# Batch 0's first two down products placed among batch 1's gate and up products

## The chip, the cores and the metric

The kernel runs on one core of one Trainium2 chip. The metric is the time that the device takes for one execution, in microseconds (us). Each kernel is timed in several runs, and the median is compared. The engines are named as the profile names them: PE is TensorE (matmuls; PEld its weight loads), DVE is VectorE, ACT is ScalarE, POOL is GpSimd, SP is SyncE, which issues DMAs here.

## The reference

A decoder layer on `x` of 2 batches x 512 rows x 512 columns: causal self-attention, cross-attention to a context of 1024 rows with int8-like weights and rows, and a feed-forward block. The change lies in the feed-forward block alone:

```
def bit_linear(x, w):            # rows of x to integers of 8 bits, w to -1, 0, 1, each with a scale
    qx = x + jax.lax.stop_gradient(activation_quant(x) - x)
    qw = w + jax.lax.stop_gradient(weight_quant(w) - w)
    return jnp.einsum('bsh,oh->bso', qx, qw)
h = jax.nn.silu(bit_linear(x, w_gate)) * bit_linear(x, w_up)     # 512 -> 2048 columns
h = rms_norm(h, ln_weight)
return bit_linear(h, w_down)                                     # 2048 -> 512 columns
x = x + _L0_ffn_ref(_layernorm(x, axis=-1), ...)
```

For every row of `h` two numbers are needed before its down product: the sum of squares (for `rms_norm`) and the largest magnitude of the weighted row (for the 8-bit scale).

## The kernel before, in words

The last part of the kernel is `tail_block` (L1771). Rows come in 8 tiles of 128; tiles 0 to 3 are batch 0, tiles 4 to 7 are batch 1. The gate and up products are cut into STEPS = 32 steps. Step i makes 512 of the 2048 hidden columns (number j) of one tile t; steps 0 to 15 are batch 0, steps 16 to 31 batch 1, and within a batch the four tiles follow each other inside each j. So the four tiles of batch 1 get their last columns in steps 28 to 31.

One step is a chain over four engines. PE: `product(i)` (L1872), 4 gate matmuls into `gate_bank` and 4 up matmuls into `up_bank`; two buffers of each, so the gate matmuls of step i wait for `silu(i-2)` and the up matmuls for `hidden(i-2)`. ACT: `silu(i)` (L1960, L1965) from the gate bank, and one step later `square(i-1)` (L1968, L1973), which sums the squares. DVE: `hidden(i)` (L2068, L2072), silu times up. POOL: `weight(i)` (L2025, L2030), times `ln_weight`, after the square. DVE's `maximum` (L2075, L2079) takes four tiles of one j at once after their weights; `maximum(31)` is the last.

When a batch's 16 steps are through, DVE makes its row scales: `square_total` (L2082), `hidden_root` (L2088, with a power taken by POOL between) and `hidden_scales` (L2094), which releases `h_inv`. Only then can the tiles of that batch be rounded: ACT's `round_hidden(t, hf)` (L1975, the instruction is recorded at the helper's L987) in two halves, DVE's `integers(t, hf)` (L2107, at L992) to bf16, PE's `transpose_hidden(t)` (L1891, L1900) in two groups of 8, and the evacuation of the first half by ACT (L1980, L1984) and of the second by DVE (L2115, L2119). `down(t)` (L1904, L1913) is 16 matmuls of 512 columns into one of two `out_bank` buffers, and DVE's `add(t)` (L2122, L2124) scales it into `x`; SP then stores that tile (L1841).

Each engine runs its own list in the order written. Where what stands is set by dictionaries keyed by step: batch 0's rounding, integers and transposes (tiles 0, 1, 2) stand behind steps 21 to 31 (`HID_ROUND`, `HID_INT`, `HID_TR`). After the steps PE's list is down 0, down 1, transpose 3, down 2, transpose 4, down 3, transpose 5, and so on to down 7. DVE's list after the steps is square_total(1), maximum(31), add 0, hidden_root(1), evacuate 3, hidden_scales(1), add 1, then for t = 2 to 7: integers and evacuation of t+2, add t.

Of the kernel before, what the change touches and what calls it, by code (L numbers as in the profile page):

```python
# [27 lines left out]
NT = R // P  # L28
# [1742 lines left out]
def tail_block(k, O, ff, rw, out):  # L1771
# [17 lines left out]
    with ExitStack() as c:  # L1789
# [28 lines left out]
        HID_ROUND = {21: (0, 0), 22: (0, 1), 23: (1, 0), 24: (1, 1), 26: (2, 0), 27: (2, 1), 29: (3, 0), 30: (3, 1)}  # L1818
        HID_INT = {22: (0, 0), 23: (0, 1), 24: (1, 0), 25: (1, 1), 27: (2, 0), 28: (2, 1), 30: (3, 0), 31: (3, 1)}
        HID_TR = {25: 0, 28: 1, 31: 2}  # L1820
        ROUND_OUT = {0: TB + 2, 1: TB + 3}
        OUT_TR = {1: TB + 2, 2: TB + 3}
        OUT_EV = {2: TB + 2, 3: TB + 3}
# [21 lines left out]
        def _(pe):  # L1845
# [17 lines left out]
            def transpose_rows(t):  # L1863
                pe.wait_ge(s["y_int"], t + 1)
                pe.wait_ge(s["ev"], rows_turn(t) - 1)
                rows = out_rows(O, t)
                for q in range(KC):
                    row = rows[:, q // 2, q % 2, :] if t < TB else y[:, t, q * P:q * P + P]
                    last = nc.tensor.transpose(p_t[t % 2][:, q * P:q * P + P], row, k.ident[:, :])  # L1869
                last.then_inc(s["tr"], 1)  # L1870
# [20 lines left out]
            def transpose_hidden(t):  # L1891
                for hf, read in enumerate(("h_eva", "h_evv")):
                    pe.wait_ge(s["h_int"], 2 * t + hf + 1)
                    if t == 0:
                        pe.wait_ge(s["ev"], 2 * NT - 1 + hf)
                    else:
                        pe.wait_ge(s[read], t)
                    b16 = p_t[hf][:, :].bitcast(BF16)
                    for n in range(8):
                        last = nc.tensor.transpose(b16[:, n * P:n * P + P],  # L1900
                                                   hq[:, t % TB, (8 * hf + n) * P:(8 * hf + n + 1) * P], k.ident16[:, :])
                    last.then_inc(s["h_tr"], 1)

            def down(t):  # L1904
                pe.wait_ge(s["h_eva"], t + 1)
                pe.wait_ge(s["h_evv"], t + 1)
                if t == 0:
                    pe.wait_ge(ff.s_down, KC * 16)
                    pe.wait_ge(s["o_t1"], NT)
                elif t >= 2:  # L1910
                    pe.wait_ge(s["done"], t - 1)
                for n in range(FC):
                    last = nc.tensor.matmul(p_o[t % 2][:, :], hT[:, t % TB, n, :], wdT[:, n, :], start=n == 0,  # L1913
                                            stop=n == FC - 1)
                last.then_inc(s["down"], 1)
# [7 lines left out]
            for i in range(STEPS):  # L1923
# [5 lines left out]
                for t in ROWS.get(i, ()):  # L1929
                    transpose_rows(t)  # L1930
                if i in HID_TR:
                    transpose_hidden(HID_TR[i])
            for t in range(NT):
                down(t)
                if 3 <= t + 2 < NT:
                    transpose_hidden(t + 2)

        @block.scalar
        def _(act):
# [5 lines left out]
            def round_out(t):  # L1945
                act.wait_ge(s["o_inv"], 2)
                rows = out_rows(O, t)
                round_product(nc, rows, soinv[:, t:t + 1], rows, k).then_inc(s["o_int"], 1)
# [19 lines left out]
            def square(i):  # L1968
                j, t = split(i)
                act.wait_ge(s["hid"], i + 1)  # L1970
                if i:
                    act.wait_ge(s["ssq"], i)
                nc.scalar.activation(sq, H[:, j, t, :], ACT.Square, accum_out=ssq4[:, t, j:j + 1]).then_inc(s["ssq"], 1)  # L1973

            def round_hidden(t, hf):  # L1975
                act.wait_ge(s["h_inv"], t // TB + 1)
                half = H[:, 2 * hf:2 * hf + 2, t, :]
                round_product(nc, half, inv[:, t:t + 1], half, k).then_inc(s["round"], 1)

            def evacuate_hidden(t):  # L1980
                act.wait_ge(s["h_tr"], 2 * t + 1)
                if t >= TB:
                    act.wait_ge(s["down"], t - TB + 1)
                nc.scalar.activation(hT[:, t % TB, 0:8, :].rearrange("p n c -> p (n c)"), p_t[0][:, :].bitcast(BF16),  # L1984
                                     ACT.Copy).then_inc(s["h_eva"], 1)
# [5 lines left out]
            for i in range(STEPS):  # L1991
                silu(i)
                if i:
                    square(i - 1)
                if i in ROUND_OUT:
                    round_out(ROUND_OUT[i])
                if i in OUT_EV:
# [5 lines left out]
                if i in HID_ROUND:  # L2003
                    round_hidden(*HID_ROUND[i])
                if i in HID_TR:
                    evacuate_hidden(HID_TR[i])
            square(STEPS - 1)
# [48 lines left out]
        def _(dve):  # L2056
            chain = Chain(dve, k.s_rows, k.row_steps)

            def dequantise_out(t):
                dve.wait_ge(s["o_mm"], t + 1)  # L2060
                nc.vector.scalar_tensor_tensor(t1[:, t % 4, :], p_o[t % 2][:, :], so[:, t:t + 1], k.swo[:, :], ALU.mult,
                                               ALU.mult).then_inc(s["o_t1"], 1)

            def row_maximum(t):
                dve.wait_ge(s["y_there"], t + 1)
                chain.step(nc.vector.tensor_reduce(xs[:, t:t + 1], y[:, t, :], AX.X, ALU.max, apply_absolute_value=True))

            def hidden(i):  # L2068
                j, t = split(i)
                dve.wait_ge(s["up"], i + 1)  # L2070
                dve.wait_ge(s["silu"], i + 1)
                nc.vector.scalar_tensor_tensor(H[:, j, t, :], p_u[i % 2][:, :], scu[:, t:t + 1], gs[:, i % 2, :],  # L2072
                                               ALU.mult, ALU.mult).then_inc(s["hid"], 1)

            def maximum(i):  # L2075
                j, t = split(i)
                tiles = slice(t + 1 - TB, t + 1)
                dve.wait_ge(s["z"], i + 1)
                chain.step(nc.vector.tensor_reduce(amax8[:, tiles, j:j + 1].rearrange("p t a -> p (t a)"),  # L2079
                                                   H[:, j, tiles, :], AX.X, ALU.max, apply_absolute_value=True))  # L2080

            def square_total(b):  # L2082
                tiles = slice(b * TB, b * TB + TB)
                dve.wait_ge(s["ssq"], (b + 1) * HALF)
                chain.link(nc.vector.tensor_reduce(ssq[:, tiles], ssq4[:, tiles, :], AX.X, ALU.add))
                nc.vector.tensor_scalar(ssq[:, tiles], ssq[:, tiles], FF * RMS_EPS, None, ALU.add).then_inc(s["total"], 1)
# [28 lines left out]
            def evacuate_hidden(t):  # L2115
                dve.wait_ge(s["h_tr"], 2 * t + 2)
                if t >= TB:
                    dve.wait_ge(s["down"], t - TB + 1)
                nc.vector.tensor_copy(hT[:, t % TB, 8:16, :].rearrange("p n c -> p (n c)"),  # L2119
                                      p_t[1][:, :].bitcast(BF16)).then_inc(s["h_evv"], 1)  # L2120

            def add(t):  # L2122
                dve.wait_ge(s["down"], t + 1)
                nc.vector.scalar_tensor_tensor(X[:, t, :], p_o[t % 2][:, :], scd[:, t:t + 1], X[:, t, :],  # L2124
                                               ALU.mult, ALU.add).then_inc(s["done"], 1)
# [10 lines left out]
            for i in range(STEPS):  # L2136
                hidden(i)
                if i in DEQUANT:
                    dequantise_out(DEQUANT[i])
                if i in STATS:  # L2140
                    rw.statistics(dve, chain, STATS[i])
                if i == VARIANCES:
                    rw.variances(chain, 1)
                if i == NORMED:
                    rw.norm_scales(dve, chain, 1)
                for t in ROW_MAX.get(i, ()):
                    row_maximum(t)
                if i == SCALES:
                    for part in range(3):
                        rw.row_scales(dve, chain, 1, part)  # L2150
                if i in MAXIMA:
                    maximum(MAXIMA[i])
                if i == HALF + 1:
                    square_total(0)
                if i == HALF + 2:
                    hidden_root(0)
                if i == HALF + 3:
                    hidden_scales(0)
                if i in HID_INT:
                    integers(*HID_INT[i])  # L2160
                if i in HID_TR:
                    evacuate_hidden(HID_TR[i])
            square_total(1)
            maximum(STEPS - 1)
            add(0)
            hidden_root(1)
            evacuate_hidden(3)
            hidden_scales(1)
            add(1)
            for t in range(2, NT):  # L2170
                if t + 2 < NT:
                    integers(t + 2, 0)
# [81 lines left out]
```

## Time and profile before

| what | us |
|---|---|
| median of 3 runs | 1022.06 |
| lowest and highest run | 1021.43, 1022.07 |
| the profiled execution's own time | 1021.23 |
| its span (first to last instruction) | 1019.2 |
| PE busy over the span | 918.9 |
| DVE busy | 710.0 |
| ACT busy | 587.8 |
| POOL busy | 310.2 |

The profile records every instruction of one execution; times in its rows count from the start of the span. `tail_block` is the stretch from 902.8 us on; the part that the change touches begins at about 971 us. Ends of matmuls are modelled and pipelined, so a group's stated length is a little longer than the time to the start of the group behind it; spacing from start to start is the better duration.

### The profile page before, as it was taken

The page shows a single profiled execution, that of the slowest core. Times are in us where ns is not written, and L with a number is a line of the kernel's source. Part 1 is how long each engine was busy: PE and PEld are TensorE (multiplying, and loading weights), DVE is VectorE, ACT ScalarE, POOL GpSimd, SP SyncE. Part 2 cuts the span into 40 slices and gives each one's busy share as a digit, 9 for nine tenths or more (in the row PEclk, how much of TensorE's full clock was granted, in tenths as well). Part 3 has the DMA queues.
Part 4 walks back from the last instruction along what each step waited for, and adds up shares of the span by engine and source line. Part 5 has one row for each costly group of instructions (what it writes and reads, how often), then busy time and mean ns, then how long its engine had stood idle before and what let it go on. Part 6 is the DMA issues. An engine that isn't in the chain of part 4 may idle for free. (4 is left out here: it accounts for less than half of the span.)

```text
span 1019.2 us, 17037 instructions
## 1 busy us (share of the span) xinstructions
PE 918.9 (90%) x5600; PEld 678.1 (67%) x5614; DVE 710.0 (70%) x1607; ACT 587.8 (58%) x1192; POOL 310.2 (30%) x224
## 2 busy tenths in 40 slices
PE   6988877798999899989998559999999999978898
PEld 5866665586888788878877436666666666643444
DVE  3422653687776776767685568888888889766894
ACT  3337231455444544545452357887888888767774
POOL 0013000000000000000000117889888989527740
PEclk9999878998999999999999878999999999989999
DMA  5798642102000210011000499877698652068001
GB/s 181 261 397 314 218 117 83 42 1 63 22 11 1 62 31 0 21 41 31 0 11 1 97 334 244 213 187 174 186 258 199 162 165 64 1 129 161 1 12 73
DMA packets 94292, 116.36 MB, mean 114 GB/s; under 512 B 32672, under 2 KB 61984, under 8 KB 94112
## 3 DMA queue, kind: packets, MB, share of 16 engines
q1 hardware_dynamic: 84640, 82.67, 30.1%
q0 software_dynamic: 9024, 31.99, 9.5%
q10 hardware_dynamic: 576, 1.05, 0.4%
q8 instruction: 28, 0.46, 0.2%
q14 instruction: 24, 0.20, 0.1%
HBM read 83.18 MB, written 26.21 MB: 107 GB/s over the span
## 5 line engine op out<-in xcount | busy, mean ns | idle before, releaser
L1566 DVE CUSTOM_DVE_ANT_0 xprobs<-xscore,mask_half 128x1024 f32<-128x1024 f32 x128 | 155.1, 1214 | 6.2 <-PE xscore L1408 5.9
L1143 POOL TENSOR_SCALAR norm<-norm,row_inv_scale 128x512 f32<-128x512 f32 x8 | 5.4, 690 | 483.1 <-DVE row_inv_scale L1190 483.1
L1489 ACT ACTIVATE xprobs<-xprobs,xneg_max 128x1024 f32<-128x1024 f32 x128 | 146.2, 1142 | 2.2 <-DVE xneg_max L1566 2.2
L1421 PE MATMUL xtrans<-identity,xprobs 128*128 128x128 f32 x1024 | 135.5, 276 | 3.1 <-ACT xprobs L1489 1.1
L1421 PEld LDWEIGHTS xtrans<-identity,xprobs 128*128 128x128 f32 x1024 | 118.9, 142 | 24.9 <-ACT xprobs L1489 7.2
L808 ACT ACTIVATE probsT_hi<-trans_bank 128x128 fp32r<-128x128 f32 (+3 forms) x128 | 55.2, 431 | 133.7 <-PE trans_bank L726 74.9
L1577 DVE COPY xprobsT<-xtrans 128x512 f32<-128x512 f32 x128 | 88.4, 691 | 40.6 <-issue 22.7
L1500 ACT ACTIVATE xprobsT<-xtrans 128x512 f32<-128x512 f32 x128 | 76.4, 597 | 57.2 <-PE xtrans L1421 55.7
L1408 PE MATMUL xscore<-packed_k,packed_q 128*128 128x512 f32 x256 | 98.1, 468 | 9.3 <-PEq L1042 8.1
L798 ACT ACTIVATE probs<-probs,neg_max 128x512 f32<-128x512 f32 (+3 forms) x128 | 71.8, 561 | 44.3 <-DVE neg_max L895 41.5
L1360 POOL TENSOR_SCALAR ffn_weight_rows<-ffn_weight_rows 128x1024 f32<-128x1024 f32 x24 | 87.4, 3642 | 2.2
L86 PE MATMUL proj_bank<-normT_hi,qk_weights_hi 128*128 128x512 f32 x160 | 66.7, 417 | 20.4 <-DVE qk_weights_lo L854 20.4
L1408 PEld LDWEIGHTS xscore<-packed_k,packed_q 128*128 128x128 f32 x256 | 40.6, 199 | 63.5 <-issue 55.5
L1437 PE MATMUL xout_bank<-xprobsT,quad_v 128*32 128x256 f32 x1024 | 81.8, 391 | 0.9 <-DVE xprobsT L1577 0.9
L901 DVE RECIPROCAL inv_denominator<-denominator 128x1 f32<-128x1 f32 x128 | 20.3, 159 | 84.6 <-PE score_bank L88 73.2
L1363 POOL TENSOR_SCALAR ffn_weight_ternary<-ffn_weight_rows 128x1024 bf16<-128x1024 f32 x24 | 66.6, 2774 | 24.6 <-DMA ternary_wg<-ffn_weight_ternary 10.3
L914 DVE TENSOR_TENSOR probsT_lo<-trans_bank,probsT_hi 128x128 fp32r<-128x128 f32 (+3 forms) x128 | 62.0, 485 | 12.4 <-ACT probsT_hi L808 10.8
L88 PE MATMUL proj_bank<-normT_hi,qk_weights_lo 128*128 128x512 f32 x160 | 65.4, 409 | 0.0
L87 PE MATMUL proj_bank<-normT_lo,qk_weights_hi 128*128 128x512 f32 x160 | 65.1, 407 | 0.0
L895 DVE CUSTOM_DVE_ANT_0 probs<-score_bank,causal 128x512 f32<-128x512 f32 (+3 forms) x128 | 60.5, 472 | 3.4 <-PE score_bank L88 3.1
L726 PE MATMUL trans_bank<-identity,probs 128*128 128x128 f32 x320 | 56.0, 273 | 0.7 <-DVE probsT_lo L914 0.6
L86 PE MATMUL proj_bank<-o_weights_hi,attn_outT_hi 128*128 128x512 f32 x128 | 51.6, 403 | 4.8 <-DVE x L934 3.4
(250 smaller groups left out, 2163.4 us busy)
## 6 DMA issues: line engine op xcount, KB each, us to landing
packed_k<-keys_split SPq DMA_DIRECT2D x32, 512.0 KB, 12.9
packed_q<-queries_split SPq DMA_DIRECT2D x28, 256.0 KB, 6.6
keys_split<-key_hi SPq DMA_DIRECT2D x16, 256.0 KB, 4.7
keys_split<-key_lo SPq DMA_DIRECT2D x16, 256.0 KB, 6.0
ctx_rows<-in_wg POOLq DMA_DIRECT2D x8, 512.0 KB, 9.4
ctx_rows<-in_wu POOLq DMA_DIRECT2D x8, 512.0 KB, 7.0
values_scratch<-value_out SPq DMA_DIRECT2D x16, 256.0 KB, 2.3
ctx_rows<-in_wd POOLq DMA_DIRECT2D x8, 512.0 KB, 7.6
```

The costliest lines, as they stand in the source:

```text
L86: nc.tensor.matmul(out, stat_hi, mov_hi, start=start, stop=False)
L88: return nc.tensor.matmul(out, stat_lo, mov_hi, start=False, stop=stop)
L798: nc.scalar.activation(sl, sl, ACT.Exp, bias=nmax[:, h % 2, i:i + 1], scale=-1.0, accum_out=den[:, h % 2, i:i + 1]).then_inc(s["exp_done"], 1)
L1360: chain.link(nc.gpsimd.tensor_scalar(w, w, -ROUND, 1.0, ALU.add, ALU.min))
L1363: chain.link(nc.gpsimd.tensor_scalar(wtern[:, :], w, -1.0, None, ALU.max))
L1408: last = nc.tensor.matmul(p_s[i % 2][:, n * 512:n * 512 + 512], qp[qq][:, h, q0:q0 + P], kp[qq][:, h, n * 512:n * 512 + 512], start=True, ...
L1421: last = nc.tensor.transpose(p_t[hp][:, h2, t * P:t * P + P], S[u % 2][:, (2 * hp + h2) * HT + t, lb * P:lb * P + P], k.ident[:, :])
L1437: last = nc.tensor.matmul(p_o[u % 2][32 * h:32 * h + 32, 0, :], vp[qq][:, lb, 32 * h:32 * h + 32], PT[:, lb % 4, h, :], start=lb == 0, sto ...
L1489: nc.scalar.activation(sl, sl, ACT.Exp, bias=nmax[:, u % 2, i:i + 1], scale=-1.0, accum_out=den[:, u % 2, i:i + 1]).then_inc(s["exp"], 1)
L1500: nc.scalar.activation(PT[:, lb % 4, 0:2, :], p_t[0][:, :, :], ACT.Copy).then_inc(s["ev_a"], 1)
L1566: nc.vector.tensor_tensor_reduce(S[u % 2][:, i, :], p_s[i % 2][:, :], mask[UNITS[u][1]][:, i % HT, :], -1.0, BIG, ALU.add, ALU.min, nmax[: ...
L1577: nc.vector.tensor_copy(PT[:, lb % 4, 2:4, :], p_t[1][:, :, :]).then_inc(s["ev_v"], 1)
```

## The change

PE gets down 0 behind step 27 and down 1 behind step 30, and transpose 3 directly behind the last step. DVE gets add 0 behind step 29 and add 1 behind step 31. ACT's, POOL's and SP's lists stay as they are, and so does every instruction: nothing is added or removed.

```
+        DOWN, ADD = {27: 0, 30: 1}, {29: 0, 31: 1}
...
         @block.tensor
                 if i in HID_TR:
                     transpose_hidden(HID_TR[i])
-            for t in range(NT):
+                if i in DOWN:
+                    down(DOWN[i])
+            transpose_hidden(3)
+            for t in range(2, NT):
                 down(t)
-                if 3 <= t + 2 < NT:
+                if t + 2 < NT:
                     transpose_hidden(t + 2)
...
         @block.vector
                 if i in HID_TR:
                     evacuate_hidden(HID_TR[i])
+                if i in ADD:
+                    add(ADD[i])
             square_total(1)
             maximum(STEPS - 1)
-            add(0)
             hidden_root(1)
             evacuate_hidden(3)
             hidden_scales(1)
-            add(1)
```

## Rows read from the trace of the kernel before

**Rows 1.** Windows: stretch, its length, busy time per engine (instructions), PE clock, DMA, GB/s
```profile
970.00:980.00 10.00, 9.28 (x54) 4.28 (x54) 9.74 (x11) 10.00 (x18) 6.25 (x5) 1.00 0.01 2
...
1000.00:1010.00 10.00, 9.89 (x74) 5.63 (x74) 6.43 (x10) 7.48 (x7) 0.00 (x0) 1.00 0.14 52
```

**Rows 2.** Chain that ended last, 984 to 1000 us: start, length, what
```profile
984.03 0.66 DVE ffn_hidden L2072
...
993.33 1.24 ACT ffn_hidden L987
...
995.34 0.62 PE transpose_bank L1900 x8
995.96 3.45 PE out_bank L1913 x16
```

**Rows 3.** Timeline of PE, 970 to 996 us; in brackets idle before and releaser
```profile
970.99 1.03 PE L1887 MATMUL up_bank<-ffn_weightsT,norm_intT 128*128 128x512 bf16 x4
971.85 1.03 PE L1881 MATMUL gate_bank<-ffn_weightsT,norm_intT 128*128 128x512 bf16 x4
...
979.80 1.04 PE L1887 MATMUL up_bank<-ffn_weightsT,norm_intT 128*128 128x512 bf16 x4 [0.28 <-DVE ffn_hidden L2072]
980.67 1.06 PE L1900 MATMUL transpose_bank<-identity,hidden_int 128*128 128x128 bf16 x16
...
989.96 3.61 PE L1913 MATMUL out_bank<-ffn_weightsT,hidden_intT 128*128 128x512 bf16 x15 [0.44 <-DVE x L2124]
994.21 0.62 PE L1900 MATMUL transpose_bank<-identity,hidden_int 128*128 128x128 bf16 x8 [0.63 <-DVE hidden_int L992]
995.34 0.62 PE L1900 MATMUL transpose_bank<-identity,hidden_int 128*128 128x128 bf16 x8 [0.51 <-DVE hidden_int L992]
```

**Rows 4.** Timeline of ACT: silu 31, square 30, evacuation 2
```profile
982.02 0.68 ACT L1965 ACTIVATE xattn_out<-gate_bank,gate_scale 128x512 f32<-128x512 f32 x1
982.59 0.63 ACT L1973 ACTIVATE xattn_out<-ffn_hidden 128x512 f32<-128x512 f32 x1
...
983.20 1.02 ACT L1984 ACTIVATE hidden_intT<-transpose_bank 128x1024 bf16<-128x1024 bf16 x1
```

**Rows 5.** Timeline of DVE, 971 to 991 us
```profile
971.64 0.68 DVE L2119 COPY hidden_intT<-transpose_bank 128x1024 bf16<-128x1024 bf16 x1
...
983.95 0.74 DVE L2072 SCALAR_TENSOR_TENSOR ffn_hidden<-up_bank,up_scale,xattn_out 128x512 f32<-128x512 f32 x1
984.61 1.10 DVE L992 TENSOR_SCALAR hidden_int<-ffn_hidden 128x1024 bf16<-128x1024 f32 x1
985.63 0.68 DVE L2119 COPY hidden_intT<-transpose_bank 128x1024 bf16<-128x1024 bf16 x1
986.23 0.15 DVE L2085 TENSOR_REDUCE sum_squares<-square_sums 128x4 f32<-128x16 f32 x1
...
986.87 2.29 DVE L2079 TENSOR_REDUCE hid_max<-ffn_hidden 128x4 f32<-128x2048 f32 x1
989.08 0.74 DVE L2124 SCALAR_TENSOR_TENSOR x<-out_bank,down_scale,x 128x512 f32<-128x512 f32 x1
```

**Rows 6.** Tile `hidden_int`, 955 to 1012 us: duration ns min/median/max
```profile
L992 DVE TENSOR_SCALAR hidden_int<-ffn_hidden x16: 675/694/1726, 965.2 to 1007.6; 128x1024 bf16<-128x1024 f32 x16
```

**Rows 7.** Line 2030, 955 to 990 us: duration ns min/median/max
```profile
L2030 POOL TENSOR_TENSOR ffn_hidden<-ffn_hidden,ln_weight x14: 1267/1277/1774, 954.3 to 985.5; 128x512 f32<-128x512 f32 x14
```

**Rows 8.** PE idle elsewhere in the kernel: timeline of PE, three restarts
```profile
439.58 0.50 PE L86 MATMUL proj_bank<-normT_hi,qk_weights_hi 128*128 128x512 f32 x1 [3.07 <-DVE qk_weights_lo L854]
...
902.78 1.94 PE L1851 MATMUL transpose_bank<-identity,xattn_out 128*128 128x128 f32 x8 [2.88 <-PEq L1273]
...
942.49 1.33 PE L1869 MATMUL transpose_bank<-identity,ffn_hidden 128*128 128x128 f32 x8 [1.72 <-POOL ffn_hidden L2023]
```

**Rows 9.** Windows, PE alone: length, busy (instructions), granted clock, DMA share, GB/s
```profile
440.00:441.00 1.00, 1.00 (x4) 0.57 0.72 204
...
443.00:445.00 2.00, 2.00 (x10) 0.86 0.00 0
...
907.00:908.00 1.00, 1.00 (x4) 0.62 1.17 200
```

More of the change, by code:

```diff
@@ L1820, in tail_block @@
         HID_TR = {25: 0, 28: 1, 31: 2}
+        DOWN, ADD = {27: 0, 30: 1}, {29: 0, 31: 1}
         ROUND_OUT = {0: TB + 2, 1: TB + 3}
@@ L1932, in _ @@
                     transpose_hidden(HID_TR[i])
-            for t in range(NT):
+                if i in DOWN:
+                    down(DOWN[i])
+            transpose_hidden(3)
+            for t in range(2, NT):
                 down(t)
-                if 3 <= t + 2 < NT:
+                if t + 2 < NT:
                     transpose_hidden(t + 2)
@@ L2162, in _ @@
                     evacuate_hidden(HID_TR[i])
+                if i in ADD:
+                    add(ADD[i])
             square_total(1)
             maximum(STEPS - 1)
-            add(0)
             hidden_root(1)
@@ L2168, in _ @@
             hidden_scales(1)
-            add(1)
             for t in range(2, NT):
```

## The prediction

> **What bounds the kernel now.** I read the windows first, then the chain that ended last, then the timelines of PE, ACT and DVE side by side. The windows show what paces each stretch [rows 1]. From 970 to 980 us ACT is busy for 10.00 of 10 us: in these steps the rounding of batch 0 makes ACT the pace, and PE, at 9.28, is only slightly less full. From 1000 us on PE is the pace (9.89 of 10). Between them lies the one place that matters, and the chain shows it [rows 2]: it does not run through PE's down products there, but from `hidden(31)` at 984.03 over DVE's maximum and scales to ACT's rounding at 993.33, DVE's integers, and back to PE with the second half of transpose 4 at 995.34; from 995.96 on it is PE work, down 3 first. So before 995 us the end is set by when batch 1's scales are ready, and `hidden(31)` starts that; behind 995 us it is set by how much PE work is left, and that work (downs 3 to 7, transposes 5 to 7) is the same in both kernels, since down 2 already fits into the wait. The reader should see that downs 0, 1 and 2 were **cover**: they ran while the scales were made. PE's own idle there was small, 0.44 + 0.63 + 0.51 = 1.6 us [rows 3].
>
> **The change, part by part.**
>
> Durations, start to start: a gate or up group takes 971.85 - 970.99 = 0.86 us, which I carry as 0.87; a down product 3.45 [rows 2, 3]; a transpose of a tile about 0.9: the row of 16 gives 1.06 with its pipelined end, against 1.03 for a group whose spacing is 0.86 [rows 3]; I carry 0.45 for each half.
>
> Down 0 moved behind step 27. It needs the evacuation of tile 0, whose DVE half runs from 971.64 for 0.68 us, to 972.32 [rows 5]. PE would otherwise start the gate group of step 28 at 971.85 [rows 3]. So it first waits 0.5 us (a new wait, and the gate of 28 is queued behind it), then computes to 972.4 + 3.45 = 975.8.
>
> From there PE is full: 8 groups (steps 28 to 31) at 0.87, transpose 1 at 0.9 and down 1 at 3.45. The up group of step 31 ends at 975.8 + 7.0 + 0.9 + 3.45 = 987.1. Before, it ended at 979.80 + 0.87 = 980.7 [rows 3]. PE reaches this point **6.4 us later**; the two downs are 6.9, the wait 0.5, and the small gaps in PE's steps, 980.67 - 971.85 - 7.9 = 0.9 us, are used up.
>
> How much of it is slack? Before, silu 31 ran at 982.02 [rows 4], although its gate group was through when PE came to wait for the up banks at about 979.5 [rows 3]: PE was 2.5 us ahead of ACT. `hidden(31)` ran at 983.95 [rows 5], 3.3 us behind the end of its up group. That lead is all the cover the moved work has; two downs are twice as much. Now `hidden(31)` starts at about 987.15, **3.2 us later**.
>
> From `hidden(31)` to `h_inv`. Two paths lead to `maximum(31)`. Through ACT and POOL: the gate of 31 ends at 986.2, silu 31 (0.57) and square 30 (0.61) run to 987.4 [rows 4], evacuation 2 waits for the first half of transpose 2 (987.1 + 0.45) and takes 0.9 to 1.0 [rows 4], so square 31 starts at 988.5 and not right behind `hidden(31)`; with 0.7 for it and 1.28 for POOL's weight [rows 7] the maximum can start at 990.6. Through DVE's own queue: `hidden` 0.66, integers 1.0, evacuation 0.6, the moved add 1 0.66, `square_total` 0.64 [each by the spacing in rows 5; the add's 0.74 leads the next instruction by 0.65], 987.15 + 3.56 = 990.7. So `maximum(31)` starts at 990.7 instead of 986.87, 3.8 us later. Add 0 no longer stands behind it, which gives back 0.65. The moved adds thus cost nothing on balance: one goes into this stretch and one goes out. That gives **+3.15 at the scales**.
>
> The one open size is the integers beside POOL. The median of this instruction is 0.69 us, the longest 1.73 [rows 6]; the one at 984.61 held DVE 1.02 [rows 5]. In the new timing it starts at 987.8, just after POOL's weight 30 has begun, and has to stand nearly all of that out, so 1.5 is likelier than 1.0. Bounds: 0.69 (-0.3 against before) and 1.73 (+0.7). I take +0.4, the value for an overlap that begins where POOL's begins, and hence **+3.5 at the scales**, with 2.8 and 4.3 as ends. The Trainium skill, "GPSIMD Engine Reference", "1. Specifications",, says that GpSimd shares its SBUF interfaces with VectorE's instructions in a two-port mode. The short and long integers in the trace agree with that. With this one at 0.69 us, POOL being free, the sum would be 0.7 lower.
>
> Behind the scales ACT rounds tile 4, DVE makes integers, PE transposes: the same instructions as before, so the second half of transpose 4 goes from 995.34 to 998.8, and the rest of PE's list follows it. **First term: +3.5 us.** No DMA is moved in its queue: SP's stores of tiles 0 and 1 merely go out earlier, DMA is at 0.01 in the window of the steps [rows 1], and the last store hangs on add 7.
>
> **Second term: the clock.** What did PE do while it waited? Before it had downs 0, 1 and 2. Now transpose 3 waits for evacuation 2 and ends at about 990.3, down 2 runs to 993.8, and transpose 4's first half, 994.21 before, comes at 997.7. PE stands idle for **3.9 us**, where its longest idle in this stretch was 0.63. Two restarts elsewhere in the kernel show what follows: after an idle of 3.07 us and after one of 2.88 us [rows 8] the granted clock went to 0.50 [rows 9], that is 1.2 GHz rather than 2.4; the restart after 1.72 us [rows 8] came in a stretch of full clock. At 0.50 each matmul takes twice its time. A window's mean gives the share of it that was low, (1 - mean)/0.5: in the first case the clock fell at about 440.1 and rose at about 443.6, 3.4 us, all of it in PE's new work; in the second it was low from the restart at 902.78 to about 907.8, 5.0 us. Of that, about 1.1 us falls beside waits for tile 4's integers, where PE is not the pace. What is left costs half its length: (3.4 - 1.1)/2 = 1.2 to (5.0 - 1.1)/2 = 2.0. Since PE restarts here with two short bursts, as in the second case, I take **+1.7**. Lower end 0 (no drop), upper end 2.5, if a low stretch of 5.0 us lies wholly on the path. The Trainium skill ("TensorE: Matmul & The Clock Gate", "Why this matters for your kernels") tells authors to leave no idle gaps of some microseconds between matmul bursts, since the clock then falls to its half. By that rule the drop is certain here and the sum stays 5.2; were it wrong for this gap, the sum would be 3.5. The trace agrees with it in the two cases above, and it speaks against this change.
>
> **Sum.** +3.5 + 1.7 = +5.2 us. Against the profiled execution's own 1021.23 that is 1026.4; that execution lies 0.8 below the median, so on the scale of the median 1022.06 I predict **1027.3 us**. A measurement of this kernel can tell about 0.2% (2.0 us) from no change.
>
> **The rivals.**
>
> Rival A, scales late but clock kept (chance 0.20). The idle does not lower the clock. For it: the gap of 1.72 us passed without loss [rows 8]. Against: both gaps near 3 us lost it, and 3.9 is longer. Time: +2.8 to +4.3, 1025.6 with +3.5.
>
> Rival B, the other side: the moved downs fill PE's gaps (0.03 faster). If PE were the pace throughout, the end would move by the idle that is filled: about 0.9 us in steps 28 to 31 and 1.6 us behind them [rows 3], less the new wait of 0.5, so -2.0 us and 1020.0. It decides from the point where `h_inv` comes by the time PE has finished down 2. For it: PE is at 9.3 and 9.9 of 10 on both sides [rows 1]. Against: `hidden(31)` hangs on the up group that now stands behind both downs, and the chain that ended last runs through it [rows 2]; it would need 6.9 us of lead where 2.5 to 3.3 are shown.
>
> Rival C, no change (0.04): ACT's and DVE's queues hide more of PE's delay than I allow, for instance if `hidden(31)` moved under 2 us. Against: the lead of 3.3 us before `hidden(31)` is all that those queues hold, and it is spent already.
>
> Rival D, costlier (0.03): a second low stretch of the clock, of 5.0 us again, follows the first, for 2.5 more: +7.7, 1029.8.
>
> That the change doesn't do what it says (down 0 stuck for its weights or bank) I exclude in size: DMA is idle by 970 us and `out_bank` was last used in the first steps, so the only wait is the 0.5 above.
>
> **How the numbers follow.** My forecast (scales late, clock lowered) has 0.70. All of A, D and the forecast are slower by over 2.0 us: 0.93 less a hundredth for A's low edge, 0.92. Within 0.2%: 0.05. Faster: 0.03. The range runs from +3.0 (no clock term, the first term 0.5 below what I take) to +7.1 (4.3 and 2.5, both upper ends, and 0.3 for the execution's scatter): 1025.1 to 1029.2.
>
> **What would show it.** Down 0 at about 972.4 and down 1 at about 982 us; `hidden(31)` at 987; add 1 ahead of `square_total`; the second half of transpose 4 near 998.8 or a little later; one idle of PE of 3 to 4.5 us in front of transpose 4's first half; a granted clock near 0.5 for some us from there; five downs and three transposes behind, taking as long as before except for that. If `hidden(31)` stands before 985.5, the first term is wrong; if the windows from 996 to 1004 show a clock of 1.00, the second is; if the chain that ended last runs through downs before 995 us, rival B holds.

## The result, and the profile after

The changed kernel takes 1028.43 us, the median of 13 runs (1025.55 to 1031.69); the kernel before, on the same chip in between, 1023.36 us, the median of 13 (1021.43 to 1028.47). The two medians differ by 5.07 us. The ratio worked out from all the runs is 1.0043, with a 95% interval of 1.0027 to 1.0059: slower by 4.4 us, between 2.8 and 6.0.

The scatter of single executions is larger than the effect, and most of it arises ahead of the change: in the ten profiles of this study tile 0 is evacuated by DVE between 967.39 and 980.70 us. The profiled execution after has its own time of 1028.91 us and a span of 1027.1, 7.9 more than before. There the evacuation of tile 0 starts at 974.33 where it was 971.64 [rows 5], ahead of the first moved instruction; 2.7 us of the 7.9 thus have nothing to do with the change. So every time below is also given as a **stretch**: from the start of that evacuation to the end of add 7, DVE's last instruction. Before it is 1016.70 - 971.64 = 45.06 us, after 1024.63 - 974.33 = 50.30: **+5.24 us**, inside the interval of the runs. Where an edit doesn't reach, such spacings agree between the profiles to 0.02 us.

Windows of the profile after, all engines (stretch, length, busy time and instructions of PE, PEld, DVE, ACT, POOL, then PE clock, DMA share, GB/s), which answer to [rows 1]:

```profile
970.00:980.00 10.00, 9.59 (x57) 4.71 (x56) 9.12 (x10) 8.43 (x16) 5.09 (x4) 1.00 0.01 2
980.00:990.00 10.00, 10.00 (x63) 5.10 (x61) 7.78 (x8) 7.53 (x14) 3.83 (x3) 1.00 0.07 26
990.00:1000.00 10.00, 5.53 (x48) 3.10 (x45) 8.54 (x19) 4.67 (x8) 3.56 (x3) 1.00 0.09 29
1000.00:1010.00 10.00, 9.03 (x57) 4.68 (x58) 5.09 (x8) 6.25 (x7) 0.00 (x0) 0.83 0.07 26
```

ACT was full in the steps and is no longer (8.43, 7.53): PE has become the pace there, at 10.00 from 980 to 990. In the stretch that follows PE has half its work (5.53 of 10), and behind that the clock is down to 0.83 on average.

The timeline of PE after, which answers to [rows 3]:

```profile
973.67 1.03 PE L1888 MATMUL up_bank<-ffn_weightsT,norm_intT 128*128 128x512 bf16 x4
975.11 3.61 PE L1914 MATMUL out_bank<-ffn_weightsT,hidden_intT 128*128 128x512 bf16 x16 [0.41 <-issue]
978.56 1.03 PE L1882 MATMUL gate_bank<-ffn_weightsT,norm_intT 128*128 128x512 bf16 x4
...
984.63 3.62 PE L1914 MATMUL out_bank<-ffn_weightsT,hidden_intT 128*128 128x512 bf16 x16
...
988.95 1.03 PE L1888 MATMUL up_bank<-ffn_weightsT,norm_intT 128*128 128x512 bf16 x4
...
993.53 3.62 PE L1914 MATMUL out_bank<-ffn_weightsT,hidden_intT 128*128 128x512 bf16 x16
1000.46 0.62 PE L1901 MATMUL transpose_bank<-identity,hidden_int 128*128 128x128 bf16 x8 [3.32 <-DVE hidden_int L992]
1001.59 0.62 PE L1901 MATMUL transpose_bank<-identity,hidden_int 128*128 128x128 bf16 x8 [0.51 <-DVE hidden_int L992]
1002.05 5.30 PE L1914 MATMUL out_bank<-ffn_weightsT,hidden_intT 128*128 128x512 bf16 x16
1007.19 1.06 PE L1901 MATMUL transpose_bank<-identity,hidden_int 128*128 128x128 bf16 x16
```

Read it from top to bottom: down 0 with its new wait of 0.41 us (the profile names no releaser, but DVE's evacuation of tile 0, on which down 0 waits, ends at 975.01); down 1 at 984.63; the up group of step 31 at 988.95; down 2; then an idle of 3.32 us; and down 3 in 5.14 us from start to start, where it took 3.45. The windows of PE alone show why (length, busy, clock, DMA share, GB/s):

```profile
1001.00:1003.00 2.00, 1.49 (x14) 0.88 0.00 0
1003.00:1005.00 2.00, 2.00 (x7) 0.50 0.27 103
1005.00:1007.00 2.00, 2.00 (x9) 0.77 0.08 28
1007.00:1009.00 2.00, 2.00 (x23) 1.00 0.00 0
```

The granted clock was at 0.50 (1.2 instead of 2.4 GHz) for some 3.4 us: 0.5 + 2.0 + 0.9, each by (1 - mean)/0.5. The chain that ended last, after (start, length, what), against [rows 2]:

```profile
975.11 3.61 PE out_bank L1914 x16
...
984.79 3.45 PE out_bank L1914 x16
988.25 0.86 PE gate_bank L1882 x4
989.11 0.88 PE up_bank L1888 x4
989.99 0.02 issue
990.01 0.75 DVE ffn_hidden L2076
990.76 1.57 DVE hidden_int L992
992.33 0.60 DVE hidden_intT L2123
992.93 0.66 DVE x L2128
...
993.87 1.14 DVE hid_max L2083
...
999.58 1.24 ACT ffn_hidden L987
...
1001.59 0.62 PE transpose_bank L1901 x8
1002.21 5.14 PE out_bank L1914 x16
```

Before, this chain came from DVE's own queue to `hidden(31)`:

```profile
983.35 0.68 DVE hidden_int L992
```

Now it comes from PE, with both moved downs in it (975.11 and 984.79). From `hidden(31)` on it takes the same way as before, over the integers, the maximum, the scales and ACT's rounding.

### The profile page after: what moved, and what is told of

Same layout as the page of the kernel before. It is cut to its first block and busy times, and to the rows that moved or that the text cites. A ratio compares the mean times of both kernels' runs of the same rounds, so it can differ in the third digit from the quotient of the medians.

```text
span 1027.1 us, 17051 instructions
## 1 busy us (share of the span) xinstructions
PE 921.8 (90%) x5614; PEld 676.7 (66%) x5614; DVE 710.6 (69%) x1607; ACT 588.3 (57%) x1192; POOL 309.6 (30%) x224
```

## The experiments

In all of them the times in us are counted from the start of tile 0's evacuation, unless they are rows of a profile.

| kernel | hidden(31) | maximum(31) | down_scale | PE idle ahead of transpose 4 | down 3 takes | stretch | ratio of runs to before (95%) |
|---|---|---|---|---|---|---|---|
| before | 12.31 | 15.23 | 20.60 | 0.63 | 3.45 | 45.06 | 1 |
| changed | 15.68 | 19.45 | 24.16 | 3.32 | 5.14 | 50.30 | 1.0043 (1.0027 to 1.0059) |
| fill14 | 15.69 | 19.46 | 24.16 | 0.29 | 3.45 | 48.62 | 1.0038 (1.0017 to 1.0059) |
| fill5 | 15.69 | 19.46 | 24.16 | 2.23 | 5.14 | 50.31 | one execution |
| extra27_30 | 15.68 | 19.17 | 26.17 | 0.34 | 3.46 | 50.62 | 1.0043 (1.0022 to 1.0065) |
| down0_at27 | 14.48 | 17.40 | 22.11 | 3.03 | 4.63 | 48.12 | 1.0026 (1.0008 to 1.0043) |
| add1_late | 15.68 | 19.16 | 23.87 | 3.03 | 5.14 | 50.02 | one execution |
| down0_at30 | 12.31 | 16.01 | 20.71 | 1.80 | 5.14 | 46.85 | 1.0009 (0.9986 to 1.0032) |
| sooner | 12.31 | 15.23 | 19.94 | 0.79 | 3.46 | 44.39 | 0.9978 (0.9959 to 0.9997) |
| sooner_max | 11.47 | 14.77 | 19.72 | 0.58 | 3.45 | 44.18 | 0.9986 (0.9969 to 1.0003) |

"Takes" is the time from the start of down 3 to the start of the transpose behind it.

**Is the second term the clock? fill14 and fill5.** The changed kernel with n idle matmuls (their result is read by nobody) between down 2 and transpose 4:

```
+            def filler(n):
+                pe.wait_ge(s["silu"], STEPS)
+                for m in range(n):
+                    nc.tensor.matmul(p_g[0][:, :], hT[:, 2, m, :], wdT[:, m, :], start=m == 0, stop=m == n - 1)
...
                 down(t)
+                if t == 2:
+                    filler(14)      # fill5: filler(5)
                 if t + 2 < NT:
```

> The changed kernel with 14 more matmuls of 512 columns (about 3.0 us) on PE between down 2 and transpose 4, into gate bank 0, which nobody reads: the output is the reference's, and only PE's idle of 3.3 us is filled. Measured from the start of tile 0's evacuation on DVE to the end of add 7: 45.1 us before, 50.3 changed. Theory (late scales +3.5, lowered clock +1.7): the clock stays at 1.00, down 3 takes 3.45 instead of 5.14 us, and the stretch is 48.6 us, 1.7 below the changed kernel, ratio to before about 1.003. Rival (all of the rise is late scales, the clock falls for another reason, such as the phase of the regulator): down 3 stays near 5.1 and the stretch near 50.3. Rival (PE's work sets the end): more work makes it 53.3.

> As fill14, but 5 matmuls (1.1 us), so that PE still idles for about 2.2 us. Theory as before leaves open whether 2.2 us are enough to lower the clock: 48.6 us for the stretch if not, up to 50.3 if so.

PE's timeline in fill14:

```profile
1003.36 3.19 PE L1921 MATMUL gate_bank<-ffn_weightsT,hidden_intT 128*128 128x512 bf16 x14
1006.83 0.62 PE L1901 MATMUL transpose_bank<-identity,hidden_int 128*128 128x128 bf16 x8 [0.29 <-DVE hidden_int L992]
1007.96 0.62 PE L1901 MATMUL transpose_bank<-identity,hidden_int 128*128 128x128 bf16 x8 [0.51 <-DVE hidden_int L992]
1008.42 3.62 PE L1914 MATMUL out_bank<-ffn_weightsT,hidden_intT 128*128 128x512 bf16 x16
```

And the window over it:

```profile
1008.00:1012.00 4.00, 4.00 (x27) 1.00 0.17 66
```

With 3 us more work PE ends 1.68 us sooner: the scales come at the same 24.16, the clock stays at 1.00, and the stretch is 48.62. So of the change's 5.24 us **3.56 are late scales and 1.68 are the clock**. 3.56 us would be a ratio of 1.0035, and the runs give 1.0038; their interval also holds the changed kernel's 1.0043, so it is the stretch, of one profiled execution each, that separates the two. In fill5 an idle of 2.23 us is left:

```profile
994.40 1.24 PE L1921 MATMUL gate_bank<-ffn_weightsT,hidden_intT 128*128 128x512 bf16 x5
997.87 0.62 PE L1901 MATMUL transpose_bank<-identity,hidden_int 128*128 128x128 bf16 x8 [2.23 <-DVE hidden_int L992]
...
999.46 5.30 PE L1914 MATMUL out_bank<-ffn_weightsT,hidden_intT 128*128 128x512 bf16 x16
```

```profile
1000.00:1002.00 2.00, 2.00 (x6) 0.50 0.06 23
```

The clock fell behind it as in the changed kernel. The rival that the clock falls for another reason, by chance of the moment, is not excluded by one execution of fill14 alone. But the ten profiles side by side speak against it: in all five with an idle of 1.80 us or more ahead of transpose 4 the clock fell to 0.50 within some 2 us of its end, and in none of the five with 0.79 us or less.

**Is the first term PE's delay in the steps? extra27_30.** The kernel before, and besides it 16 idle matmuls each behind steps 27 and 30:

```
+            def idle_products(t):
+                pe.wait_ge(s["h_eva"], t + 1)
+                pe.wait_ge(s["h_evv"], t + 1)
...
+                for n in range(FC):
+                    nc.tensor.matmul(p_o[t % 2][:, :], hT[:, t % TB, n, :], wdT[:, n, :], start=n == 0,
+                                     stop=n == FC - 1)
...
                     transpose_hidden(HID_TR[i])
+                if i in {27: 0, 30: 1}:
+                    idle_products({27: 0, 30: 1}[i])
```

> The kernel before, with downs 0 and 1 where they were, and besides 16 idle matmuls each behind steps 27 and 30 (same operands, same bank, same waits as the moved downs; overwritten later): no computation is changed. It delays PE in the steps as the change does and leaves the downs as cover for the scales. Theory: hidden(31) 3.2 to 3.4 us late against tile 0's evacuation, the scales about 3 us late, PE without an idle over 1.5 us and so at clock 1.00; the stretch is 45.1 + 3.5 to 4.3 = 48.6 to 49.4 us (PE's own list, 6.9 us longer, ends about when the scales do). Rival (PE's work sets the end): +6.9, 52.0. Rival (slack in ACT and DVE hides it): under 46.5.

`hidden(31)` is late by 3.37 us exactly as in the changed kernel, so that part is PE's delay alone: no add was moved here. The scales were expected about 3 us late and are 5.57 late; the stretch, 50.62, is 1.2 us above the range that I gave, and the clock has no part in it (1.00). DVE's timeline shows what I had left out:

```profile
994.67 0.74 DVE L2136 SCALAR_TENSOR_TENSOR x<-out_bank,down_scale,x 128x512 f32<-128x512 f32 x1
995.33 0.15 DVE L1765 TENSOR_TENSOR newton<-rstd 128x4 f32<-128x4 f32 x1
...
997.73 0.69 DVE L2131 COPY hidden_intT<-transpose_bank 128x1024 bf16<-128x1024 bf16 x1 [1.65 <-PE transpose_bank L1900]
```

The evacuation of tile 3 stands between the Newton step (the last part of `hidden_root`) and the scales in DVE's list, and waits 1.65 us for transpose 3, which on PE stands behind downs 0 and 1. So with the downs kept as cover and PE late, PE's list reaches into the scales by another door. PE's own list would have ended hardly sooner: down 2 started at 997.46 and ran for 3.46, to 1000.9, with transpose 4 at 1001.42.

**Do both moved downs cost alike? down0_at27 and down0_at30.** Down 0 alone, with down 1 and add 1 where they were:

```
-        DOWN, ADD = {27: 0, 30: 1}, {29: 0, 31: 1}
+        DOWN, ADD = {27: 0}, {29: 0}        # down0_at30: {30: 0}, {31: 0}
...
+            down(1)
             transpose_hidden(3)
...
             hidden_scales(1)
+            add(1)
```

> Half of the change: down 0 behind step 27 and add 0 behind step 29, down 1 and add 1 as before. Carried through by the spacings of the rows: PE is 3.0 to 3.5 us late at step 31, its lead over ACT of 2.5 to 3.3 us hides most, hidden(31) comes 1.5 to 2 us late, add 0 is out of the scales' way (-0.65), the scales come 1.0 to 1.4 us late; PE idles 2.9 us ahead of transpose 4. Theory: the stretch is 46.1 to 46.5 us with the clock kept, up to 48 with it lowered. Rival (each moved down costs the same): half of 5.2, 47.7 with the clock at 1.00. Rival (filling PE's gaps gains): under 45.

> Down 0 alone, behind step 30, add 0 behind step 31. PE's lead over ACT at the end of the steps is 2.5 us and over DVE 3.3, so one down product of 3.45 is nearly hidden. Theory: hidden(31) within 0.5 us of the kernel before (12.31 after the evacuation), down_scale at 20.6 to 21.4, PE idle of 1.9 us ahead of transpose 4; end at 45.1 to 45.9 with the clock kept, and up to 1.3 more if 1.9 us are enough to lower it (2.2 were in fill5). Rival (any moved down costs some 2.6): 47.7.

At 27 `hidden(31)` is 2.17 us late and the scales 1.51, both a little over what I expected (1.5 to 2, and 1.0 to 1.4), and the clock is lowered ahead of down 3, which takes 4.63. The second half of transpose 4 is slow too (its row has 1.04 where others have 0.62):

```profile
995.88 0.62 PE L1901 MATMUL transpose_bank<-identity,hidden_int 128*128 128x128 bf16 x8 [3.03 <-DVE hidden_int L992]
997.01 1.04 PE L1901 MATMUL transpose_bank<-identity,hidden_int 128*128 128x128 bf16 x8 [0.51 <-DVE hidden_int L992]
997.84 4.79 PE L1914 MATMUL out_bank<-ffn_weightsT,hidden_intT 128*128 128x512 bf16 x16
```

The stretch of 48.12 (expected up to 48) is 1.51 + 1.55 over before; the 1.55 is what is left beside the scales. It is 2.2 under the changed kernel: the second down costs 2.05 us at the scales (24.16 - 22.11), the first 1.51, because PE's lead hides part of the first. At 30, `hidden(31)` isn't late at all (12.31), and the scales are 0.11 late. Yet the stretch is 46.85, 1.79 longer, and nearly all of that is the clock, which fell behind an idle of only 1.80 us and cost 1.68 where I had allowed up to 1.3:

```profile
994.63 0.62 PE L1901 MATMUL transpose_bank<-identity,hidden_int 128*128 128x128 bf16 x8 [1.80 <-DVE hidden_int L992]
...
996.22 5.30 PE L1914 MATMUL out_bank<-ffn_weightsT,hidden_intT 128*128 128x512 bf16 x16
```

```profile
998.00:1000.00 2.00, 2.00 (x6) 0.53 0.35 131
```

This is the purest form of the second term: as far as the scales go, this down product could be moved almost for free, but at its old place it had filled PE's wait, and without it the clock fell. It is read from one profiled execution; the runs (1.0009, 0.9986 to 1.0032) can't tell this kernel from the one before.

**Do the moved adds cost nothing? add1_late.** The changed kernel, add 1 behind the scales:

```
-        DOWN, ADD = {27: 0, 30: 1}, {29: 0, 31: 1}
+        DOWN, ADD = {27: 0, 30: 1}, {29: 0}
...
             hidden_scales(1)
+            add(1)
```

> The changed kernel with add 1 back behind the scales (add 0 stays behind step 29), so that neither add stands between the last integers of batch 0 and the scales. From the start of tile 0's evacuation: changed kernel, down_scale at 24.16 us, end at 50.30. Theory (DVE's queue sets the start of maximum 31): the scales come 0.66 sooner, down_scale at 23.5, end at 49.65 with the clock lowered as before. Rival (square 31 and POOL's weight set it): 23.9 to 24.16, end 50.0 to 50.3.

The rival holds: 0.29 us sooner, not 0.66. POOL's timeline and DVE's:

```profile
985.23 1.29 POOL L2034 TENSOR_TENSOR ffn_hidden<-ffn_hidden,ln_weight 128x512 f32<-128x512 f32 x1 [0.38 <-ACT xattn_out L1977]
```

```profile
986.11 0.44 DVE L2090 TENSOR_SCALAR sum_squares<-sum_squares 128x4 f32<-128x4 f32 x1
986.55 2.29 DVE L2083 TENSOR_REDUCE hid_max<-ffn_hidden 128x4 f32<-128x2048 f32 x1
```

POOL's last weight ends at 986.52 and the maximum starts at 986.55: with the add gone, ACT and POOL set it. They are ready only 0.29 us before DVE's queue was in the changed kernel. The last part of `square_total`, beside POOL's weight, takes 0.44 us here, as it did before the change [rows 5], where POOL's last weight ended at 986.83 and the maximum started at 986.87.

**If the scales set the end, what shortens it? sooner and sooner_max.** The kernel before, with down 2 written to gate bank 0, which is free once silu 31 is through, so that it waits for no add and add 0 can go behind the scales; sooner_max also has `30: 27` of `MAXIMA` as `29: 27`:

```
             def down(t):
+                out = p_g[0] if t == 2 else p_o[t % 2]
...
-                elif t >= 2:
+                elif t == 2:
+                    pe.wait_ge(s["silu"], STEPS)
+                elif t > 2:
                     pe.wait_ge(s["done"], t - 1)
...
             maximum(STEPS - 1)
-            add(0)
...
             hidden_scales(1)
+            add(0)
             add(1)
```

> The kernel before with the scales' chain made shorter instead: down 2 writes gate bank 0 and waits for no add, so add 0 can go behind the scales, together with add 1. The computation is the same. Theory (the scales set the end up to transpose 4, and PE still has downs 0 to 2 as cover): down_scale 0.66 sooner, at 19.95, end at 44.4 us against 45.06; ratio about 0.9994, below what the runs can tell, so the stretch decides. Rival (PE's work sets the end already): 45.06.

> As sooner, with maximum 27 behind step 29 instead of step 30, so that hidden(31) doesn't wait behind it. Theory: hidden(31) 0.7 to 1.3 us sooner, down_scale at 19.2 to 19.6, end at 43.7 to 44.1 us, unless maximum 27 holds hidden(30) so long that PE or ACT stop for it: then 44.4 or more. Rival: no change against sooner.

The row behind the maximum of step 31 in sooner is the Newton step itself, with no add between:

```profile
991.09 2.29 DVE L2082 TENSOR_REDUCE hid_max<-ffn_hidden 128x4 f32<-128x2048 f32 x1
993.29 0.15 DVE L1765 TENSOR_TENSOR newton<-rstd 128x4 f32<-128x4 f32 x1
```

The scales come 0.66 us sooner and the end 0.67: what is taken off this chain comes off the end one to one, in the direction opposite to the change. sooner_max brings `hidden(31)` 0.84 sooner, of which 0.22 reach the scales, short of the 0.4 to 0.7 expected, and the stretch is 44.18, 0.88 under before. The rest of the 0.84 is lost in two places. The integers behind `hidden(31)` now take 1.40 us and not 1.02, beside a weight of POOL that had begun 0.35 us before them. And the evacuation of tile 3 now waits for transpose 3, behind downs 0 and 1, as in extra27_30:

```profile
993.95 0.69 DVE L2122 COPY hidden_intT<-transpose_bank 128x1024 bf16<-128x1024 bf16 x1 [0.27 <-PE transpose_bank L1900]
```

So the cover has an end: once the scales come this much sooner, the two downs stand in their way. The runs' ratios, 0.9978 and 0.9986, agree with that direction, though the second interval holds 1; stretches of -0.67 and -0.88 us are 0.9993 and 0.9991, within their intervals, and the runs alone couldn't tell these two kernels apart. By the stretch both are shorter than the kernel before and the changed one.

## Why the prediction was right

I predicted +5.2 us; the stretch has +5.24, the runs +4.4 (2.8 to 6.0). The median of 1028.43 lies 1.1 above my 1027.3 because the kernel before, run beside it, had itself gone up, from 1022.06 to 1023.36. The two terms are right in kind and in size, but that +5.2 meets 5.24 so closely is in part luck, since errors inside both terms cancelled. Step by step, before and after counted from the same evacuation:

- **Down 0 and its new wait.** 0.41 us against 0.5.
- **PE's delay at step 31.** Its up group ends (start + 0.87) at 15.49 against 9.03 before: 6.46 later, predicted 6.4.
- **The lead that hides it.** `hidden(31)` is 3.37 late, predicted 3.2. down0_at30 bears the lead out from the other side: one down product at the end of the steps made `hidden(31)` not late at all.
- **`hidden(31)` to the scales.** At `down_scale` it is +3.56, predicted +3.5, and here small errors cancelled. `hidden(31)` is 0.17 later than I had it. The integers took 1.58 us and not 1.02, 0.56 more where I had allowed 0.4; for an overlap that begins where POOL's begins, the integers at 970.00 in the kernel before already had 1.73. Against that, `square_total` took 0.26 us where I had carried 0.64 from [rows 5]: that row's 0.44 stood beside POOL's last weight, and now POOL is through by then and it takes 0.17. So the maximum starts 4.22 us late, predicted 3.8 + 0.4, and the loss of add 0 behind it gives back 0.66. "One add in, one out" was right in sum. But the add that went in is worth only 0.29, since ACT and POOL end that close to DVE's queue (I had 990.6 against 990.7 + 0.4).
- **The integers beside POOL.** POOL's weight 30 had just begun when the integers started, as predicted:

```profile
990.52 1.27 POOL L2034 TENSOR_TENSOR ffn_hidden<-ffn_hidden,ln_weight 128x512 f32<-128x512 f32 x1 [3.31 <-ACT xattn_out L1977]
```

```profile
990.68 1.65 DVE L992 TENSOR_SCALAR hidden_int<-ffn_hidden 128x1024 bf16<-128x1024 f32 x1
...
993.70 0.17 DVE L2090 TENSOR_SCALAR sum_squares<-sum_squares 128x4 f32<-128x4 f32 x1
```

  The Trainium skill, "GPSIMD Engine Reference", "1. Specifications", has the two engines share SBUF interfaces, with contention for VectorE's instructions in a two-port mode. The trace agrees as to the length: 1.65 us here, 0.69 where POOL is silent. Which mode this instruction ran in, no row says.
- **The clock.** Predicted +1.7, measured 1.68 by fill14. The idle was 3.32 us, predicted 3.9: down 2 began 0.5 later than I had put it, because transpose 3 waited for both evacuations of tile 2 (0.76 and 0.85 us), the second of which stood behind the long integers. For the size I had leaned on the second of my two earlier restarts (5.0 us at half clock), but the low stretch measured 3.4, as in the first, and began only at about 1002.5, inside down 3, so that all of it lay on the path: 3.4/2 = 1.7. I had taken a longer stretch and deducted 1.1 us for waits; that the two errors cancelled is luck. The Trainium skill, "TensorE: Matmul & The Clock Gate", "Why this matters for your kernels", warns of idle gaps of some microseconds between matmul bursts. The trace agrees at 3.32 us; but the clock fell behind gaps of 2.23 and 1.80 us too.
- **Rival A** (clock kept) is refuted for this kernel and is what fill14 makes of it: 48.62. **Rival B** (filling PE's gaps gains) failed on the lead, as argued. The sign that I had set for it was badly drawn, though: the chain that ended last does run through downs before 995 us (975.11 and 984.79), and yet the stretch is 5.24 us longer. These downs stand ahead of `hidden(31)` and delay it; only downs between `hidden(31)` and transpose 4 would have spoken for B. **Rival C** fails with `hidden(31)`, which moved by 3.37 us and not by under 2, and **rival D** since the clock stayed at 1.00 from 1007 us to the end of PE's work. My support for A, the gap of 1.72 us that lost nothing [rows 8], was weak: 1.80 us in down0_at30 lost all of 1.68.

## What to carry to other kernels

Work that an engine does while it waits for something else costs nothing where it is, as long as the wait is longer than the work. In this kernel, moving it to where PE was a few us ahead of the pace cost what exceeded the lead, and the wait that it left behind lowered TensorE's clock besides. Before moving work "to a better place", look for what the chain of waits runs through at its old place: if it isn't that work, the work is cover, and the thing to shorten is the chain (here add 0 between the last maximum and the scales, and maximum 27 ahead of the last `hidden`, -0.7 to -0.9 us by the stretch). Where the effect is smaller than the runs' scatter, count from an instruction just ahead of the change to the end.

## What the runs showed of the hardware

Behind an idle of 1.80 us ahead of transpose 4 the granted clock went to 0.50, and so it did behind those of 2.23, 3.03 and 3.32 us, while 1.72 us at another place [rows 8] had no such fall behind it. In all five kernels with such an idle the low stretch comes to 3.4 us, by (1 - mean)/0.5. In four of them, with an idle of 1.80 to 3.32 us, all of it fell on down 3, which took 5.14 instead of 3.45 us. In the fifth, down0_at27 with 3.03 us, it came a little earlier and fell in part on the transposes: down 3 took 4.63. In these five the length of the idle didn't set the price. What decides between 1.72 and 1.80 us whether the clock falls these runs don't settle, since what PE did around those gaps differs as well.

DVE's integers and POOL's weight lengthen each other by who begins first. In the kernel before, the integers at 983.35 began 0.04 us ahead of a weight: DVE took its usual 0.68 us and POOL 1.77 instead of 1.27. In the changed kernel POOL had begun 0.16 us ahead: POOL took 1.27 us and DVE 1.65.
